# A two-layer graph network on one core: where layer 2's target term is made, and other forms of keys, split of x and biases

**Profile.** The page is one execution under the profiler, slowest core; times in us unless marked ns, Lnnn a source line. Parts: engine busy times, 40 slices in busy tenths (PEclk is TensorE's granted clock), DMA queues, the critical chain, the costliest instruction groups (busy, mean ns, idle before and its releaser), DMA issues.

```text
span 214.0 us, 5152 instructions
## 1 busy us (share of the span) xinstructions
PE 181.9 (85%) x2044; PEld 165.3 (77%) x2044; DVE 174.3 (81%) x518; ACT 118.6 (55%) x225; POOL 42.4 (20%) x61
## 2 busy tenths in 40 slices
PE   0516279889989999999989999999999999999950
PEld 0105179677978997888878979979899999999950
DVE  1879799999899999999998998972022974989874
ACT  2415536669878897987877997977321100111111
POOL 7478863002200296004003000000000000000000
PEclk9999999999999999999999999999999999999997
DMA  1333010000000000000000000000000010011000
GB/s 40 105 100 108 27 13 3 0 3 1 5 0 5 2 3 0 3 0 4 0 4 0 5 0 3 2 3 0 3 0 3 0 26 13 5 36 27 18 21 19
DMA packets 8650, 3.26 MB, mean 15 GB/s; under 512 B 7910, under 2 KB 8175, under 8 KB 8625
## 3 DMA queue, kind: packets, MB, share of 16 engines
q1 hardware_dynamic: 7825, 1.98, 4.4%
q0 software_dynamic: 800, 0.93, 1.8%
HBM read 2.09 MB, written 0.81 MB: 14 GB/s over the span
## 4 chain that ended last, share of the span: by engine, by line
PE 61%; DVE 24%; DMA 6%; ACT 3%; issue 3%; ACTq 0%; DVEq 0%
PE pset L977 17%; PE acc L934 15%; PE pset L920 12%; PE acc L977 8%; DVE ohr L528 7%; DVE ohl L528 7%; PE epb L961 3%; DMA x_nat<-in_x_tiles 3%; DMA adj<-in_edges,adj 2%; DMA adj<-in_dst 2%; PE epb L949 2%; PE epb L969 2%; DVE adj L518 1%; ACT adj L786 1%; PE epb L962 1%
## 5 line engine op out<-in xcount | busy, mean ns | idle before, releaser
L786 ACT ACTIVATE adj<-pset 125x1000 bf16<-125x1000 f32 (+7 forms) x100 | 81.0, 836 | 19.1 <-PE pset L920 15.8
L934 PE MATMUL acc<-x,adj 125*125 125x195 bf16 x625 | 67.9, 252 | 0.0
L920 PE MATMUL pset<-ohr,ohl 128*125 128x125 bf16 x625 | 55.2, 233 | 12.6 <-DVE ohr L528 11.6
L920 PEld LDWEIGHTS pset<-ohr,ohl 128*125 128x125 bf16 x625 | 47.4, 146 | 18.6 <-issue 8.9
L934 PEld LDWEIGHTS acc<-x,adj 125*125 125x125 bf16 x625 | 57.2, 139 | 0.2
L528 DVE TENSOR_TENSOR ohl<-iota,keys 128x1000 bf16<-128x1000 bf16 (+1 forms) x79 | 53.1, 672 | 1.4 <-ACT keys L769 1.3
L528 DVE TENSOR_TENSOR ohr<-iota,keys 128x1000 bf16<-128x1000 bf16 (+1 forms) x79 | 52.9, 670 | 0.0
L977 PE MATMUL pset<-z,adj 125*125 125x192 bf16 x425 | 37.0, 247 | 0.0
L977 PEld LDWEIGHTS pset<-z,adj 125*125 125x125 bf16 x425 | 35.5, 136 | 0.4 <-issue 0.2
L862 ACT ACTIVATE x<-x 125x192 f32<-125x192 f32 (+2 forms) x6 | 2.6, 427 | 32.4 <-DVE x L648 32.4
L377 POOL CAST stats<-se 125x15 bf16<-125x15 f32 x5 | 5.6, 1111 | 66.4 <-DMA se<-se_scratch 66.4
(11 more groups left out here) (122 smaller groups left out, 178.3 us busy)
## 6 DMA issues: line engine op xcount, KB each, us to landing
x_nat<-in_x_tiles SPq DMA_DIRECT2D x1, 406.2 KB
x_nat<-in_x_tiles SPq DMA_DIRECT2D x1, 375.0 KB
out<-x SPq DMA_DIRECT2D x2, 187.5 KB
out<-x SPq DMA_DIRECT2D x3, 93.8 KB
adj<-in_dst SPq DMA_DIRECT2D x1, 208.5 KB
out<-x SPq DMA_DIRECT2D x1, 125.0 KB
adj<-in_edges,adj POOLq DMA_INDIRECT x5, 4.4
adj<-in_edge_attr,adj POOLq DMA_INDIRECT x5, 4.4
```

The source lines that it names most:

```text
L786: ins = act.activation(adj4[0:Q, g, :, i * WD:(i + n) * WD].rearrange("p h (w e) -> p h w e", e=WD), rows[:, w - k * SET:w - k * SET + n, ...
L920: ins = pe.matmul(pset[k % 2][0:Q, i // 4, i % 4 * 128:i % 4 * 128 + WD * G], ohl[k % 3][:, i // 2, :, i % 2], ohr[k % 3][:, i // 2, :, i ...
L934: ins = pe.matmul(acc[g % 2][0:Q, 0:XW], adj4[0:Q, g, h, :], x3[:, h, :], start=(h == 0), stop=(h == G - 1))
```

**Old kernel.**

- median of 3 runs: 216.01 us (215.91 to 216.07)
- profiled execution: 215.79 us, span 214.0 us
- busy, matmuls of TensorE (PE): 181.9 us (85%)
- busy, VectorE (DVE): 174.3 us (81%)
- busy, ScalarE (ACT): 118.6 us (55%)
- busy, GpSimd (POOL): 42.4 us (20%)
- chain that ended last, by engine: PE 61%, DVE 24%, DMA 6%, ACT 3%, issue 3%
- chain by line, the largest: PE L977 into pset 17% and into acc 8%, PE L934 15%, PE L920 12%, DVE L528 into ohr 7% and into ohl 7%

**Computes.**

```python
def _mp_layer(x, src, dst, edge_attr, W, b):
    # src2, dst2, ea2: with the self loops
    x_i = x[dst2]
    x_j = x[src2]
    msg = jnp.concatenate([x_i, x_j, ea2], axis=1) @ W + b
    agg = jax.ops.segment_sum(msg, dst2, num_segments=n)
    return jax.nn.relu(agg)
...
h = _mp_layer(x, src, dst, edge_attr, W1, b1)      # 64 -> 128
out = _mp_layer(h, src, dst, edge_attr, W2, b2)    # 128 -> 64
out = jax.nn.log_softmax(out, axis=1)
return _layernorm(x + out, axis=-1)
```

**Modification.**

- The target term: the matmuls of the vector (degree, attribute sum) with the bias rows, and the multiply-add on VectorE for each group, are gone from the epilogue. ScalarE's copy takes the product of the own row from the other columns of z's bank into base instead. Behind layer 1, VectorE computes (base + b2) * degree + attribute sum * last row of W2 in four instructions over groups 0 to 11, and, after the first batch of layer 2, in four more over groups 12 to 24. b2 and that row are loaded into all 125 partitions by two more transfers.
- The keys: six instructions for each block on VectorE instead of eight, and two copies on ScalarE, with scale and offset, instead of one. The iota begins at 128.
- x's split into three parts goes in two halves (12 and 13 groups) instead of one piece, in another order among the first one-hot sets and copies.
- The biases' split goes from GpSimd to ScalarE and VectorE, over 128 columns instead of 192.

The declarations of tiles and semaphores are cut from the diff.

```diff
--- before.py
+++ after.py
@@ -67,6 +67,8 @@
 XA = 12
 KB = 12
 ROUND = 12582912.0
+LIFT = 64.0
+CODE = 128.0
 MID = N // 2
 BATCHES = ((0, 6), (6, 12), (12, 16), (16, 19), (19, 22), (22, 25))
 
@@ -91,7 +93,8 @@
         w1c = sb("w1c", [128, HID], FP32)
 
         bmask = sb("bmask", [KB, 3], FP32)
-        bw = sb("bw", [KB, HID + C], BF16)
+        bw = sb("bw", [KB, HID], BF16)
+        b2w2 = sb("b2w2", [Q, 2, C], FP32)
         w2c = sb("w2c", [HID, 2 * C], FP32)
         ident = sb("ident", [128, 128], FP32)
         ident16 = sb("ident16", [128, Q], BF16)
...
@@ -204,6 +205,7 @@
         f_c = late([Q, BG])
         f_var = late([Q, BG])
         assert used[0] <= G * XW
+        f_t = x3_flat[:, G * XW - 2 * 13 * C - 1:G * XW - 1].bitcast(FP32).rearrange("p (a b) -> p a b", a=13)
 
         pset = [pb(f"pset{s}", [128, 2, 512], FP32) for s in range(2)]
         acc = [pb(f"acc{s}", [128, 512], FP32) for s in range(2)]
...
@@ -339,7 +346,7 @@
             gp.wait_ge(consts, 2)
             gp.tensor_copy(ident16[:, :], ident[:, 0:Q]).then_inc(consts, 1)
             gp.memset(ones_f[:, :], 1.0)
-            gp.iota(iota2[:, :, :], [[1, SLOTS], [0, 2]], base=0, channel_multiplier=0,
+            gp.iota(iota2[:, :, :], [[1, SLOTS], [0, 2]], base=int(CODE), channel_multiplier=0,
                     allow_small_or_imprecise_dtypes=True).then_inc(consts, 1)
             gp.memset(keys[:, :, WINDOWS:WINDOWS + 1], 0.0).then_inc(consts, 1)
             gp.memset(attrs[:, :, SLOTS - LOOPS:SLOTS], 0.0).then_inc(loops_ready, 1)
@@ -384,23 +391,6 @@
                 gp.wait_ge(sech, 4 * j + 4)
                 gp.tensor_copy(s2, r[:, :, 1:2].broadcast_to(wide)).then_inc(se_parts, 1)
 
-
-            p0, p1, p2 = (bpart[:, k, :] for k in range(3))
-            r0, r1 = brest[:, 0, :], brest[:, 1, :]
-            done = [1]
-
-            def blink(ins):
-                done[0] += 1
-                ins.then_inc(bchain, 1)
-                gp.wait_ge(bchain, done[0])
-
-            gp.wait_ge(bchain, 1)
-            gp.wait_ge(b_in, 16 * 4)
-            blink(gp.tensor_copy(p0, brows))
-            blink(gp.tensor_tensor(r0, brows, p0, ALU.subtract))
-            blink(gp.tensor_copy(p1, r0))
-            blink(gp.tensor_tensor(r1, r0, p1, ALU.subtract))
-            gp.tensor_copy(p2, r1).then_inc(bchain, 1)
 
             for j in range(J):
                 split_sums(j)
@@ -484,7 +474,7 @@
                 pick_row(j)
             dve.wait_ge(consts, 2)
             dve.tensor_reduce(bmask[:, :], ident[0:KB, 0:KB].rearrange("p (a b) -> p b a", b=3), AX.X, ALU.add)\
-               .then_inc(bchain, 1)
+               .then_inc(bmask_ready, 1)
             for j in range(1, J):
                 offset(j)
 
@@ -492,24 +482,20 @@
 
                 dve.wait_ge(pairs_in[j], 16)
                 dve.wait_ge(loops_ready, 2)
-                ins = dve.tensor_scalar(d_f[:, j, :], pairs[:, j, 1::2], thr[:, j:j + 1], None, ALU.subtract)
-                dve.tensor_scalar(hi_q[:, j, :], pairs[:, j, 0::2], 1.0 / Q, 0.5 / Q - 0.5, ALU.mult, ALU.add)
-                link(ins)
+                dve.tensor_scalar(d_f[:, j, :], pairs[:, j, 1::2], thr[:, j:j + 1], None, ALU.subtract)
+                link(dve.tensor_scalar(q_f[:, j, :], pairs[:, j, 0::2], -float(Q // 2), 1.0 / Q, ALU.add, ALU.mult))
 
             def key_tiles(j):
 
-                link(dve.scalar_tensor_tensor(out=w_f[:, j, :], in0=d_f[:, j, :], scalar=-float(WD - 1),
-                                              in1=d_f[:, j, :], op0=ALU.add, op1=ALU.mult))
-                link(dve.tensor_scalar(hi_f[:, j, :], hi_q[:, j, :], ROUND, ROUND, ALU.add, ALU.subtract))
+                link(dve.tensor_scalar(hi_f[:, j, :], q_f[:, j, :], ROUND, LIFT - ROUND, ALU.add, ALU.add))
 
             def key_sums(j):
 
-                dve.tensor_scalar(p_f[:, j, :], w_f[:, j, :], 0.0, 8192.0, ALU.is_gt, ALU.mult)
-                link(dve.scalar_tensor_tensor(out=m_f[:, j, :], in0=hi_f[:, j, :], scalar=float(WD),
-                                              in1=d_f[:, j, :], op0=ALU.mult, op1=ALU.add))
-                dve.scalar_tensor_tensor(out=lo_f[:, j, :], in0=hi_f[:, j, :], scalar=-float(Q), in1=pairs[:, j, 0::2],
-                                         op0=ALU.mult, op1=ALU.add)
-                dve.tensor_tensor(key_f[:, j, :], m_f[:, j, :], p_f[:, j, :], ALU.add).then_inc(key_ready, 1)
+                link(dve.scalar_tensor_tensor(out=m_f[:, j, :], in0=d_f[:, j, :], scalar=1.0 / WD, in1=hi_f[:, j, :],
+                                              op0=ALU.mult, op1=ALU.add))
+                dve.tensor_tensor(lo_f[:, j, :], q_f[:, j, :], hi_f[:, j, :], ALU.subtract)
+                dve.scalar_tensor_tensor(out=key_f[:, j, :], in0=d_f[:, j, :], scalar=float(WD - 1), in1=m_f[:, j, :],
+                                         op0=ALU.is_le, op1=ALU.mult).then_inc(key_ready, 1)
 
             def attr_sums(j, r0, r1):
 
@@ -533,6 +519,23 @@
                         op=ALU.is_equal)
                 ins.then_inc(oh_ready, 1)
 
+            def rest_of_x(i, a, b):
+
+                dve.wait_ge(xs_ready, i + 1)
+                dve.tensor_tensor(x_rest[:, a:b, :], x_nat[:, a:b, :], x3[:, a:b, 0:C], ALU.subtract).then_inc(xs_rest, 1)
+
+            def low_of_x(i, a, b):
+
+                dve.wait_ge(xm_ready, i + 1)
+                dve.tensor_tensor(x3[:, a:b, 2 * XC:2 * XC + C], x_rest[:, a:b, :], x3[:, a:b, XC:XC + C], ALU.subtract)\
+                   .then_inc(xl_ready, 1)
+
+            def bias_rest(k):
+
+                before = brows if k == 0 else brest[:, k - 1, :]
+                dve.wait_ge(bp_ready, k + 1)
+                dve.tensor_tensor(brest[:, k, :], before, bpart[:, k, :], ALU.subtract).then_inc(br_ready, 1)
+
             def reduce_sums(g):
 
                 i, m = divmod(g, EP)
@@ -547,12 +550,8 @@
                 a, b = EPILOGUES[i]
                 n = b - a
                 dve.wait_ge(hi_ready, i + 1)
-                dve.tensor_tensor(u[i % 2][:, 0:n, 0:C], z_cols(n)[:, :, 0:C], z3[:, a:b, 0:C], ALU.subtract)
-                for m in range(n):
-                    ins = dve.scalar_tensor_tensor(out=base[:, a + m, :], in0=z_cols(n)[:, m, C:2 * C],
-                                                   scalar=stats[:, a + m, 0:1], in1=base[:, a + m, :],
-                                                   op0=ALU.mult, op1=ALU.add)
-                ins.then_inc(rest_ready, 1)
+                dve.tensor_tensor(u[i % 2][:, 0:n, 0:C], z_cols(n)[:, :, 0:C], z3[:, a:b, 0:C], ALU.subtract)\
+                   .then_inc(rest_ready, 1)
 
             def z_low(i):
 
@@ -564,16 +563,19 @@
             key_distances(0)
             key_tiles(0)
             key_sums(0)
+            rest_of_x(0, 0, XA)
             dve.wait_ge(consts, 8)
             dve.wait_ge(keys_ready, 1)
-            for k in range(3):
-                onehots(k)
-            dve.wait_ge(xs_ready, 2)
-            dve.tensor_tensor(x_rest, x_nat[:, :, :], x3[:, :, 0:C], ALU.subtract).then_inc(xs_rest, 1)
+            onehots(0)
+            onehots(1)
+            bias_rest(0)
+            low_of_x(0, 0, XA)
+            onehots(2)
+            rest_of_x(1, XA, G)
+            bias_rest(1)
+            attr_sums(0, 0, WD)
             onehots(3)
-            dve.wait_ge(xs_ready, 3)
-            dve.tensor_tensor(x3[:, :, 2 * XC:2 * XC + C], x_rest, x3[:, :, XC:XC + C], ALU.subtract).then_inc(xs_ready, 1)
-            attr_sums(0, 0, WD)
+            low_of_x(1, XA, G)
 
             for k in range(4, NSETS):
                 for j in range(1, J):
@@ -582,7 +584,8 @@
                 onehots(k)
                 if k == 10:
 
-                    dve.wait_ge(bchain, 6)
+                    dve.wait_ge(bp_ready, 3)
+                    dve.wait_ge(bmask_ready, 1)
                     r0, r1 = brest[:, 0, :], brest[:, 1, :]
                     link(dve.tensor_scalar(r0, bpart[:, 0, :], bmask[:, 0:1], None, ALU.mult))
                     link(dve.scalar_tensor_tensor(out=r1, in0=bpart[:, 1, :], scalar=bmask[:, 1:2], in1=r0,
@@ -628,6 +631,26 @@
                 fpost(ins)
                 dve.wait_ge(fch, fc[0])
 
+            def base_of(a, b):
+
+                def over(t):
+                    return t.unsqueeze(2).broadcast_to([Q, b - a, C])
+
+                def along(k):
+                    return b2w2[:, k:k + 1, :].broadcast_to([Q, b - a, C])
+
+                late_part = f_t[:, 0:b - a, :]
+                dve.tensor_tensor(base[:, a:b, :], base[:, a:b, :], along(0), ALU.add)
+                flink(dve.tensor_tensor(late_part, over(se[:, a:b]), along(1), ALU.mult))
+                flink(dve.tensor_tensor(base[:, a:b, :], base[:, a:b, :], over(stats[:, a:b, 0]), ALU.mult))
+                flink(dve.tensor_tensor(base[:, a:b, :], base[:, a:b, :], late_part, ALU.add))
+
+            dve.wait_ge(b2_in, 16 * 2)
+            for j in range(J):
```

(70 more changed lines are left out.)

**Estimate beforehand.** It took VectorE's comparisons and TensorE's matmuls to bound the kernel alternately through layer 1, then TensorE from 165 to 206 us. Start, layer 1 and stall: 216.0 - 1.2 - 3.9 + 2.0 = 212.9 us, range 211.0 to 216.0 us.

**After the run.** Change in run time: -3.3%.

The kernel after takes 208.85 us (median of 4 runs, 208.82 to 208.97), beside 215.96 us for the kernel before on the same chip. The ratio is 0.967, with a 95% interval from 0.966 to 0.969: 7.1 us faster. The predicted time was 212.9 us with a range of 211.0 to 216.0 us, so the sign was right and the gain was more than twice the forecast, outside the range.

The account below looks back on a forecast made before the run.

Parts of the forecast that it names:

- VectorE's load in layer 1: In layer 1, base updates (5.5 us) and two key instructions per block vanish; 2.3 us gained from VectorE's stretches of the chain.
- The bias matmuls: In layer 1, TensorE's 25 bias matmuls (3.1 us) vanish; 1.6 us gained from TensorE's stretches of the chain.
- The start: At the start, halves of x's split remove VectorE's idle 1.26 us and fill the wait for keys; 1.2 us gained.
- The stall: Behind layer 1, four VectorE instructions delay the first bank's read, so TensorE's seventh group of layer 2 waits; 2.0 us lost.
- The second part of the term: About 4 us of VectorE work behind layer 2's first batch, claimed to fit into its idle time before the second batch.
- The way to the slower side: Layer 1 bound by TensorE nearly throughout, gaining only 1 us; two stalls cost 3 us: about 218 us; slower 0.13.

**Why the prediction had the direction right and the gain too small.**

The kernel went from 215.96 to 208.85 us, where 212.9 us was predicted. The main cause is that work was taken from whichever engine ended last. By the traces this gave 2.1 us at the start, where x's split went in halves into idle time; 4.3 us in layer 1, from VectorE's lighter load where its comparisons ended last; and 2.5 us from the bias matmuls that TensorE no longer does where it ended last. A stall of 2.0 us behind layer 1 goes against it. That is 6.9 us, and the two spans differ by 6.8 us. The four parts of the change tried alone gave 2.7 us (the target term, with its stall), 2.2 us (x in halves), 1.5 us (the keys) and 0.6 us (the biases). The mechanism was the predicted one; three terms of the sum were too small.

- **VectorE's load in layer 1: the term that missed most.** The prediction counted only where VectorE ends last, which is right, but put that at 2.3 us. The traces show 4.3 us (of the 79 sets of 8 windows that build the adjacency, 1.3 us lie between sets 4 and 11, 3.0 us in the stretches that end at sets 25, 44 and 53). In these stretches three groups of base updates of 0.57 us stood on the chain of the kernel before, 1.7 us, and the shorter keys gave 0.4, 0.5 and 0.3 us, as a kernel with the new keys alone showed. A part of the rest was not in the sum at all: GpSimd's split of the biases, beside the comparisons, stretched them from 0.67 us to 0.81 to 0.99 us. With that split alone moved away, the kernel before took 0.6 us less. The base updates put back into the kernel after cost 2.3 us in two of four runs and 3.9 us in the other two; what parts these is open.
- **The bias matmuls: too small by 0.9 us.** The prediction had their busy time right (3.1 us for 25) and counted 1.6 us of it. They gave 2.5 us: 0.43 us at each of four of the seven epilogues inside layer 1, and 0.74 us at the last two, behind it. At the other three the comparisons end last soon afterwards (at sets 25, 44 and 53), in both kernels, and what TensorE had gained was used up there. With three such matmuls put back into each epilogue, the kernel after took 211.46 us, 2.6 us more. An epilogue's three matmuls also cost more than their busy time, 0.43 us from neighbour to neighbour against 0.35 us busy.
- **The start: too small by 0.9 us.** Predicted 1.2 us, measured 2.1 us up to the fifth set. The prediction named both sources, the idle 1.26 us between the two subtractions and the first half of 0.95 us hidden in the wait for the keys, and then counted about one of them. Halves alone, with nothing else changed, saved 2.2 us there and 2.2 us in the time.
- **The stall: right.** Predicted 2.0 us: four instructions of VectorE over 768 columns, the target term of 12 groups, at 0.95 us each ahead of its read of the PSUM bank that TensorE needs next. The trace has them at 0.96 us and the stall at 1.97 us, both in the full change and with the target term alone.
- **The second part of the term: right.** The four instructions behind the first batch of layer 2 were taken to vanish in VectorE's idle time; the seventh group had started 6.98 us earlier than before, and the thirteenth, behind them, 6.93 us earlier.
- **The way to the slower side did not come.** It needed layer 1 to be bound by TensorE nearly throughout, and a second stall behind the first batch. VectorE still ended last at sets 11, 44 and 53, where TensorE bounded the change had taken work from it as well, and there was no second stall.

The Trainium skill, page "TensorE: Matmul & The Clock Gate", section "LDWEIGHTS (loading the stationary operand)", has the time of a weight load go by the number of its columns, whatever the contraction rows. By its formula 125 columns are 104 ns, an estimate from that page. The trace of the kernel before agrees in kind: its 25 loads of 12 rows and 125 columns for the bias matmuls took 127 to 133 ns each, hardly less than the median of 139 ns for the 625 loads of 128 rows and 125 columns in the building, and both lie above the estimate. A bias matmul with only 12 rows and 64 moving columns held TensorE for 0.13 us (0.38 us for three).

**What to carry to other kernels.**

A small matmul in an epilogue is priced by the interval between its neighbours' starts, and whether it counts is read at its own place, not from its engine's share of the chain: look which engine's work the chain goes through there. Where two engines take turns as the bound, lay before and after side by side by loop iteration. A step in the saving names the engine that gained it, but it stays only if that engine still ends last at the next point where the two meet; here the steps of 0.43 us ahead of sets 25, 44 and 53 did not stay. Work that is moved behind a stage with slack should stand behind the read that frees the next engine's buffer, as four instructions of 0.96 us ahead of it cost 2.0 us here.

**What the runs showed of the hardware that was not expected.**

VectorE's comparison of two bfloat16 operands in SBUF took 0.67 us alone and 0.81 to 0.99 us beside GpSimd instructions of 0.67 to 0.84 us that touch 12 partitions and 192 columns. With these over 128 columns (0.62 to 0.72 us) it took 0.76 to 0.88 us, and with them gone 0.68 us in the same place. The Trainium skill, page "SBUF — State Buffer", section "Who interferes with whom", says that a VectorE instruction with two SBUF inputs contends with a GpSimd instruction that reads SBUF. The trace agrees: the comparisons beside the full split were 0.14 to 0.32 us longer, each by less than the length of one GpSimd instruction.

GpSimd's own work was longer too. Its longest issue of a gather of attributes took 7.72 us in the kernel after, against 2.61 us in the kernel before. VectorE was busy without a gap from 20 to 29 us in the kernel after, but so it was with x in halves alone, where its longest such issue took 1.81 us; the reason is open. GpSimd has no piece in the chain of the kernel after.
